# Function-table loads of ScalarE issued by hand in the routed blocks of a four-layer token tower

## The chip, the cores and the metric

The kernel runs on all 8 cores of one Trainium2 chip. Every core runs the same program on its share of the images. The metric is the time on the device, in microseconds, of the slowest core. The engines of a core are called as in the profile: PE (TensorE), PEld (its weight loads), DVE (VectorE), ACT (ScalarE), POOL (GpSimd) and SP (SyncE, which issues the transfers).

## What is computed

64 images become 64 tokens of 64 features each, and four layers of a mixer and a routed feed-forward block follow. Cut to what matters here:

```python
h = _L0_tok_ref(x, W, b)                                  # wavelet maps, resized, projected
h = h + _L0_attn_ref(_layernorm(h), ...)                  # sigmoid gates over pairs of tokens
h = h + _L0_ffn_ref(_layernorm(h), ...)                   # routed: 8 experts, gelu
h = h + _L1_attn_ref(_layernorm(h), ...)                  # softmax attention: exp
h = h + _L1_ffn_ref(_layernorm(h), ...)                   # routed: 8 experts, gelu
h = h + _L2_attn_ref(_layernorm(h), ...)                  # k = exp(clip(..)); sigmoid(r) * wkv / sum_k
h = h + _L2_ffn_ref(_layernorm(h), ...)                   # routed: 8 experts of 256, gelu
h = h + _L3_attn_ref(_layernorm(h), ...)                  # linear attention
h = h + _L3_ffn_ref(_layernorm(h), ...)                   # routed: 16 experts, relu
```

## The kernel before

The first part of the program (wavelets, the first mixer) works on all 64 images on every core. From then on each core keeps only its own 8 images, 512 tokens, in two groups g = 0 and 1 of 256 tokens. This second part, called the routed blocks here, is a sequence of blocks (n, g) with n = 0 to 3; block n means mixer n and the experts of layer n.

All engines walk through the same numbered slots. A planner that runs while the program is built (`plan`) puts each step of each mixer, and each step of the experts, into a slot; every engine then issues its own instructions of that step in that slot. So the order of each engine's instructions is fixed, and engines meet only through semaphores. `blocks_act` is ScalarE's walk: in each slot it first advances the mixers (`a0_act` to `a3_act`) and then, if the slot has an expert step, calls `expert_act`.

One expert step k works on 128 hidden features (of one expert, in layer 1 of two): PE projects up (`expert_up`, L1358, two matmuls), ScalarE applies the gelu with bias and writes it back (`expert_act`, L1385), PE projects down (`expert_down`, L1369, four matmuls), DVE multiplies by the routing weight and adds (L1410). The down projection of a step is issued two slots after its up projection, so PE has the first three up projections behind it when it waits for the first gelu. Layers 0, 1 and 2 use `ACT.Gelu`, layer 3 `ACT.Relu`. Routing of a layer ends with a tanh on ScalarE (`route_tanh`, L1548) that turns the gap between two logits into weights; the expert steps of a layer begin in the slots behind the first group's tanh.

Mixer 1 uses an exponential (L1654) for the softmax. Mixer 2 (`a2_act`) copies the transposed tokens of a group from PSUM in four pieces (L1765, L1766), then, two steps later, waits for the key projection on PE (L1723) and for its clipping on DVE (L1789, semaphore `s_kin`), and takes two exponentials (L1771 of the keys, L1772 of the gate). PE sums the first over the tokens (L1728); DVE multiplies it by the values (L1793), multiplies the sum by one plus the second (L1796), takes the reciprocal (L1799) and multiplies (L1803); PE transposes the result (L1737).

At the end of a mixer the tokens are normalised (DVE L419), transposed by PE (L521), copied by ScalarE rounded to the short format (L532), and DVE writes the rest of the split (L538); then come the router's logits (PE L1516).

ScalarE evaluates a function from a loaded table. No load is written in the program: the build puts one in front of an activation whose function is not in the table loaded last. The helper `load_table(column, function)` (L556, L557) is an activation of one column of a constant into a scratch tile that nobody reads; its purpose is only that such a load is placed there. It stands three times in the program before: sigmoid at the start (L1250), exp in the last part of the first mixer (L1170), gelu ahead of the first expert step of layer 0 (L613).

Of the kernel before, what the change touches and what calls it, by code (L numbers as in the profile page):

```python
# [12 lines left out]
ACT = mybir.ActivationFunctionType  # L13
# [23 lines left out]
def build(nc, a, out):  # L37
    ctx = ExitStack()
    with ctx:
# [507 lines left out]
        def split_tokens_act(s, n, g):  # L547
            b = ring.wait_filled(s, ("tokens", n, g))
            high_act(b, 0, n, g)
# [6 lines left out]
        def load_table(column, function):  # L556
            nc.scalar.activation(TABLE[:, column:column + 1], HALFPOW[:, 0:1], function)  # L557
# [819 lines left out]

        def expert_act(s, k):
            n, g, c = STEPS[k]
            if n == 2 and g == 0 and c == 0:  # L1380
                s.wait_ge(s_b1a, 1)
            if k >= 3:
                s.wait_ge(s_down, k - 2)
            s.wait_ge(s_up, k + 1)
            nc.scalar.activation(HB[:, k % 3, :], PS[:, ZBANKS[k % 3], 0:2 * GC], GELU[n], bias=w[f"b1_{n}"][:, c:c + 1]  # L1385
                                 ).then_inc(s_hact, 1)
# [119 lines left out]
        def copy_bank(s, key, dst):  # L1506
            b = ring.wait_filled(s, key)
            nc.scalar.copy(dst, PS[:, b, 0:GC]).then_inc(ring.drain(key), 1)
# [37 lines left out]
        def route_tanh(s, n, g):  # L1546
            s.wait_ge(route[n]["gap"], g + 1)
            nc.scalar.activation(RV[:, 5, block(g, TJ)], RV[:, 3, block(g, TJ)], ACT.Tanh, scale=0.5).then_inc(route[n]["tanh"], 1)  # L1548
# [16 lines left out]
        def route_copy(s, n, g):  # L1565
            E = NE[n]
            b = ring.wait_filled(s, ("weights", n, g))
            nc.scalar.copy(WT[0:2 * E, MG * (n % 2) + g, :], PS[0:2 * E, b, 0:GC]).then_inc(ring.drain(("weights", n, g)), 1)
# [7 lines left out]
        def tile3(t):  # L1576
            return t.rearrange("p (j e) -> p j e", j=TJ)

        def by_row(t):
            return t.rearrange("p (i b e) -> p b i e", i=TI, b=2)  # L1580
# [125 lines left out]
        def a2_buffers(g):  # L1706
            pairs = lane(2, g)[:, 0:2 * GC].rearrange("p (b n) -> p b n", b=2)
            return (pairs, *(piece(2, g, i) for i in range(1, 6)))
# [50 lines left out]
        def a2_act(s, g):  # L1759
            XPS, RT_, KK, KV, RR, DN = a2_buffers(g)  # L1760
            yield 1
            bank = ring.wait_filled(s, ("x", 2, g))
            for b in range(2):
                src = PS[64 * b:64 * b + 64, bank, 0:GC]
                nc.scalar.copy(XPS[0:64, b, :], src)  # L1765
                ins = nc.scalar.copy(tile3(XPS[64:128, b, :])[:, :, 1:NT], tile3(src)[:, :, 0:NT - 1])  # L1766
            ins.then_inc(ring.drain(("x", 2, g)), 1)
            yield 3
            x = ring.wait_filled(s, ("k", 2, g))
            s.wait_ge(s_kin, g + 1)  # L1770
            nc.scalar.activation(KK, KK, ACT.Exp).then_inc(s_kexp, 1)  # L1771
            nc.scalar.activation(by_row(RR), krv_bank(x)[:, :, :, 64:128], ACT.Exp, scale=-1.0).then_inc(s_rexp, 1)  # L1772
            yield 8
            copy_bank(s, ("r", 2, g), RT_)
            yield 13
            split_tokens_act(s, 2, g)
            yield 15
            route_tanh(s, 2, g)
            yield 17
            route_copy(s, 2, g)  # L1780

        def krv_bank(x):
            return PS[:, x:x + 2, 0:3 * D * TI].rearrange("p b (i m) -> p b i m", i=TI)
# [209 lines left out]
        def blocks_act(s):  # L1993
            running = threads(s, (a0_act, a1_act, a2_act, a3_act), None)
            for t in range(SLOTS):
                if t == SPREAD_AT:
                    images_act(s)
                for thread in running:
                    thread.run(t)
                if t in STEP_IN:  # L2000
                    expert_act(s, STEP_IN[t])
                if t == BASE_AT:
                    own_base_act(s)
                if SPLIT_FROM[0] <= t < SPLIT_FROM[0] + 4:
                    split_quarter_of_3_act(s, t - SPLIT_FROM[0])
# [189 lines left out]
```

## Time and profile before

| what | us |
|---|---|
| time, median of 3 runs (lowest to highest) | 325.23 (324.91 to 327.74) |
| time of the profiled execution | 323.85 |
| its span on the slowest core, core 1 | 322.0 |
| spans of the 8 cores | 314.7 to 322.0 |
| busy: PE 237.3, DVE 204.4, ACT 161.9, POOL 98.6 | of 322.0 |
| table loads on ScalarE | 7, each 1.28 |

The profile is one execution; its span runs from the first to the last instruction on a core, and the time of that execution is a little longer than the span. In a timeline a line gives the start, the busy time, the engine, the line of the program, the operation and, in brackets, how long the engine stood idle in front of it and what ended that. `PEclk` is the clock granted to PE as a share of 2.4 GHz; only 0.5 and 1 occur, and other numbers are means over a stretch in which it changed.

### The profile page before, as it was taken

The page shows a single profiled execution, that of the slowest core. Times are in us where ns is not written, and L with a number is a line of the kernel's source. Part 1 is how long each engine was busy: PE and PEld are TensorE (multiplying, and loading weights), DVE is VectorE, ACT ScalarE, POOL GpSimd, SP SyncE. Part 2 cuts the span into 40 slices and gives each one's busy share as a digit, 9 for nine tenths or more (in the row PEclk, how much of TensorE's full clock was granted, in tenths as well). Part 3 has the DMA queues.
Part 4 walks back from the last instruction along what each step waited for, and adds up shares of the span by engine and source line. Part 5 has one row for each costly group of instructions (what it writes and reads, how often), then busy time and mean ns, then how long its engine had stood idle before and what let it go on. Part 6 is the DMA issues. An engine that isn't in the chain of part 4 may idle for free.

```text
span 322.0 us, 7289 instructions; the slowest of 8 cores (314.7 to 322.0 us)
## 1 busy us (share of the span) xinstructions
PE 237.3 (74%) x2818; PEld 174.2 (54%) x2818; DVE 204.4 (63%) x610; ACT 161.9 (50%) x260; POOL 98.6 (31%) x104
## 2 busy tenths in 40 slices
PE   0365686979597977585866974695669899799793
PEld 0021242676464644242756963584459878677692
DVE  0013146784979998994755786788563645856764
ACT  1010111667958899899735643434244544445351
POOL 7000203354978782986020352001211000001010
PEclk9978799979999989969955897559555999999878
DMA  7999999700000177300313000000000000000000
GB/s 148 249 252 248 253 235 211 181 7 5 18 21 4 35 173 235 96 2 0 134 33 103 0 3 0 1 2 0 1 0 0 2 0 3 1 2 0 3 8 10
DMA packets 11538, 21.57 MB, mean 67 GB/s; under 512 B 7392, under 2 KB 8560, under 8 KB 10352
## 3 DMA queue, kind: packets, MB, share of 16 engines
q1 hardware_dynamic: 11504, 21.10, 26.6%
q8 instruction: 23, 0.38, 0.5%
q14 instruction: 11, 0.09, 0.1%
HBM read 19.65 MB, written 0.39 MB: 62 GB/s over the span
## 4 chain that ended last, share of the span: by engine, by line
PE 37%; DVE 26%; DMA 14%; issue 9%; ACT 9%; POOL 2%; SPq 1%; DVEq 0%; POOLq 0%; ACTq 0%
DMA IMAGES<-in_x 14%; PE PS L1369 10%; PE PS L1358 6%; DVE XT L1052 4%; DVE BIG L1052 3%; ACT XT L1087 2%; PE PS L872 2%; PE PS L1106 2%; DVE XA L369 2%; PE PS L1516 1%; ACT BIG L1087 1%; PE PS L1419 1%; DVE LNS L367 1%; DVE XS L538 1%; DVE XO L1410 1%
## 5 line engine op out<-in xcount | busy, mean ns | idle before, releaser
L1369 PE MATMUL PS<-p_w,BIG 128*128 128x128 f32 x352 | 63.1, 310 | 8.2 <-DVE XO L1410 3.2
L1369 PEld LDWEIGHTS PS<-p_w,BIG 128*128 128x128 f32 x352 | 53.8, 218 | 12.2 <-ACT BIG L1385 10.2
L1385 ACT ACTIVATE BIG<-PS,p_b 128x256 f32<-128x256 f32 x88 | 40.7, 474 | 34.2 <-PE PS L1358 33.4
L1358 PE MATMUL PS<-XS,WSPLIT 128*128 128x256 f32 x176 | 45.6, 360 | 2.1 <-DVE XS L538 2.1
L1087 ACT ACTIVATE BIG<-BIG 128x1408 f32<-128x1408 f32 (+3 forms) x22 | 34.5, 1594 | 10.8 <-DVE BIG L1052 10.8
L1087 ACT ACTIVATE XT<-XT 128x1408 f32<-128x1408 f32 (+3 forms) x22 | 34.4, 1594 | 3.5 <-DVE XT L1052 3.5
L1358 PEld LDWEIGHTS PS<-XS,WSPLIT 128*128 128x128 f32 x176 | 31.1, 229 | 5.3 <-DVE XS L538 2.2
L872 PE MATMUL PS<-IMAGES,p_rowmap 112*32 112x448 f32 x112 | 15.8, 695 | 21.2 <-DMA p_colmap<-in_colmap 13.0
L1052 DVE TENSOR_TENSOR BIG<-p_w,PS 128x1024 f32<-128x1024 f32 (+4 forms) x29 | 29.9, 1063 | 0.5 <-PE PS L1106 0.5
L1106 PE MATMUL PS<-XT,p_w 128*32 128x64 f32 (+7 forms) x512 | 22.3, 315 | 10.1 <-ACT XT L1087 10.0
L1052 POOL TENSOR_TENSOR XT<-p_w,WORK 128x640 f32<-128x640 f32 (+3 forms) x18 | 25.7, 1441 | 10.7 <-PE PS L1106 10.7
L1052 DVE TENSOR_TENSOR XT<-p_w,PS 128x1024 f32<-128x1024 f32 (+3 forms) x26 | 27.7, 1093 | 0.6 <-PE PS L1106 0.6
L391 POOL TENSOR_TENSOR LNS<-LNS,HALFPOW 128x8 f32<-128x8 f32 x5 | 8.7, 1734 | 61.0 <-DVE LNS L382 61.0
L1052 POOL TENSOR_TENSOR BIG<-p_w,WORK 128x640 f32<-128x640 f32 (+3 forms) x15 | 22.8, 1527 | 11.6 <-PE PS L1106 8.4
L414 POOL TENSOR_TENSOR SMALL<-MV,HALFPOW 128x2 f32<-128x2 f32 x10 | 7.0, 701 | 62.0 <-DVE MV L403 62.0
L1106 PE MATMUL PS<-BIG,p_w 128*32 128x64 f32 (+7 forms) x512 | 20.9, 298 | 5.6 <-ACT BIG L1087 5.6
L1106 PEld LDWEIGHTS PS<-XT,p_w 128*32 128x32 f32 x512 | 12.2, 116 | 17.9 <-ACT XT L1087 15.6
L1410 DVE SCALAR_TENSOR_TENSOR HO<-PS,BIG,HO 128x64 f32<-128x64 f32 x64 | 14.4, 278 | 11.0 <-PE PS L1369 10.2
L913 DVE COPY XM<-PS 112x512 f32<-112x512 f32 x8 | 5.5, 688 | 25.1 <-PE PS L882 24.9
L905 ACT COPY BIG<-PS 128x448 f32<-128x448 f32 x4 | 2.1, 533 | 35.5 <-PE PS L872 35.5
L872 PEld LDWEIGHTS PS<-IMAGES,p_rowmap 112*32 112x32 f32 x112 | 3.4, 123 | 29.5 <-DMA p_colmap<-in_colmap 13.0
L1106 PEld LDWEIGHTS PS<-BIG,p_w 128*32 128x32 f32 x512 | 11.5, 111 | 13.9 <-ACT BIG L1087 9.5
(247 smaller groups left out, 437.2 us busy)
## 6 DMA issues: line engine op xcount, KB each, us to landing
IMAGES<-in_x SPq DMA_DIRECT2D x7, 1568.0 KB, 18.3
p_w<-in_w SPq DMA_DIRECT2D x2, 1024.0 KB, 5.5
XT<-in_x SPq DMA_DIRECT2D x1, 1568.0 KB, 21.2
p_w<-in_w SPq DMA_DIRECT2D x2, 544.0 KB, 4.4
LNB<-XA SPq DMA_DIRECT2D x32, 32.0 KB, 4.5
p_w<-in_w SPq DMA_DIRECT2D x3, 256.0 KB, 3.8
p_w<-in_w SPq DMA_DIRECT2D x1, 512.0 KB, 3.5
p_w<-in_w SPq DMA_DIRECT2D x1, 288.0 KB, 3.8
```

The lines of the kernel that those rows point to most:

```text
L369: nc.vector.scalar_tensor_tensor(out=tiles(XC, g) if mid is None else mid, in0=over(stat(st, 0, g, n), n), scalar=-1.0 / D, in1=src, op0=A ...
L391: nc.gpsimd.tensor_tensor(deviation, stat(st, 2, g, n), HALFPOW[:, 0:n], ALU.pow).then_inc(S["rstd"], 1)
L414: nc.gpsimd.tensor_tensor(stat(st, 3, g), MV[:, TJ * g:TJ * g + TJ, 1], HALFPOW[:, 0:TJ], ALU.pow).then_inc(S["rstd"], 1)
L872: ins = nc.tensor.matmul(PS[32 * g:32 * g + 32, b, 0:448], w["rowmap"][:, c, :], images[0:112, 2 * g:2 * g + 2, c, :], start=c == 0, stop= ...
L913: copy(YTS[:, u % 2], PS[0:112, b, :].rearrange("p (i c m) -> p i c m", i=2, c=2)).then_inc(s_yts, 1)
L1052: return tensor_tensor(gate_half(x, half), u, c, ALU.add)
L1087: nc.scalar.activation(GATE[x % 4][:, 0:n], GATE[x % 4][:, 0:n], ACT.Sigmoid).then_inc(s_gate, 1)
L1106: ins = nc.tensor.matmul(score_half(q, half)[32 * g:32 * g + 32], w["w0"][:, k, :], gate[:, p - first + h, par], start=k == 0 and half == ...
L1358: ins = nc.tensor.matmul(PS[:, ZBANKS[k % 3], 0:2 * GC], w1_part(n, low, c), XS[:, g, :], start=low == 0, stop=low == 1)
L1369: ins = nc.tensor.matmul(PS[:, YBANKS[Y_OF[k] % 2], block(j, P)], HB[:, k % 3, block(TI * (j % 2) + j // 2, P)], down_weights(n, c), start ...
L1385: nc.scalar.activation(HB[:, k % 3, :], PS[:, ZBANKS[k % 3], 0:2 * GC], GELU[n], bias=w[f"b1_{n}"][:, c:c + 1]).then_inc(s_hact, 1)
L1410: nc.vector.scalar_tensor_tensor(out=acc, in0=PS[:, YBANKS[Y_OF[k] % 2], block(2 * j + i, D)], scalar=combine_weights(n, g)[:, j, e:e + 1] ...
```

## The change

Two calls of `load_table` are put into ScalarE's program, which issue three more dummy activations. In `expert_act` one for gelu stands in front of the waits of the first expert step of layer 1 and of layer 2. In `a2_act` one for exp stands behind the four copies of the first group, ahead of the step that waits for the keys. No wait, no other instruction and no slot changes. Layer 0, mixer 1 and layer 3 stay as they are.

```diff
         def expert_act(s, k):
             n, g, c = STEPS[k]
+            if n in (1, 2) and g == 0 and c == 0:
+                load_table(1, ACT.Gelu)
             if n == 2 and g == 0 and c == 0:
                 s.wait_ge(s_b1a, 1)
             if k >= 3:
...
                 nc.scalar.copy(XPS[0:64, b, :], src)
                 ins = nc.scalar.copy(tile3(XPS[64:128, b, :])[:, :, 1:NT], tile3(src)[:, :, 0:NT - 1])
             ins.then_inc(ring.drain(("x", 2, g)), 1)
+            if g == 0:
+                load_table(0, ACT.Exp)
             yield 3
             x = ring.wait_filled(s, ("k", 2, g))
             s.wait_ge(s_kin, g + 1)
```

## Rows read from the trace of the kernel before

**Rows 1.** The page, part 4: the last chain's shares by engine.

```profile
PE 37%; DVE 26%; DMA 14%; issue 9%; ACT 9%; POOL 2%; SPq 1%; DVEq 0%; POOLq 0%; ACTq 0%
```

**Rows 2.** Spans and mean granted clock of two cores.

```profile
core 1: 322.0 us, clock 0.848
...
core 3: 321.3 us, clock 0.844
```

**Rows 3.** The chain in order of time, core 1: start, us, what.

```profile
222.83 1.28 ACT L1771
```

**Rows 4.** Timeline of ACT, core 1: start, us, engine, line, operation, [idle before].

```profile
174.74 0.20 ACT L557 ACTIVATE TABLE<-HALFPOW 128x1 f32<-128x1 f32 x1
174.85 0.18 ACT L615 ACTIVATE RV<-RV 64x1 f32<-64x1 f32 x1
...
194.24 1.28 ACT L1654 ACT_TABLE_LOAD   x1
...
206.11 1.28 ACT L1385 ACT_TABLE_LOAD   x1 [0.67 <-PE PS L1358]
207.41 1.20 ACT L1385 ACTIVATE BIG<-PS,p_b 128x256 f32<-128x256 f32 x3
...
222.83 1.28 ACT L1771 ACT_TABLE_LOAD   x1 [1.81 <-DVE XM L1789]
224.13 0.31 ACT L1771 ACTIVATE XM<-XM 128x128 f32<-128x128 f32 x1
...
237.93 1.28 ACT L1385 ACT_TABLE_LOAD   x1 [1.09 <-PE PS L1358]
239.22 1.21 ACT L1385 ACTIVATE BIG<-PS,p_b 128x256 f32<-128x256 f32 x3
```

**Rows 5.** Timeline of PE, core 1.

```profile
211.30 0.47 PE L521 MATMUL PS<-p_I,XO 128*128 128x128 f32 x1
...
239.75 1.22 PE L1369 MATMUL PS<-p_w,BIG 128*128 128x128 f32 x4 [1.07 <-ACT BIG L1385]
...
243.12 0.47 PE L521 MATMUL PS<-p_I,LNB 128*128 128x128 f32 x1
...
244.52 0.77 PE L1358 MATMUL PS<-XS,WSPLIT 128*128 128x256 f32 x2
...
245.80 0.77 PE L1358 MATMUL PS<-XS,WSPLIT 128*128 128x256 f32 x2
...
256.02 0.49 PE L1358 MATMUL PS<-XS,WSPLIT 128*128 128x256 f32 x2
...
256.71 0.48 PE L1358 MATMUL PS<-XS,WSPLIT 128*128 128x256 f32 x2
```

**Rows 6.** Timeline of DVE, core 1.

```profile
210.78 0.86 DVE L1410 SCALAR_TENSOR_TENSOR HO<-PS,BIG,HO 128x64 f32<-128x64 f32 x4
211.78 0.29 DVE L1429 TENSOR_TENSOR HO<-HO,PS 128x128 f32<-128x128 f32 x1
212.18 0.59 DVE L538 TENSOR_TENSOR XS<-PS,XS 64x128 fp32r<-64x128 f32 x2
...
224.07 0.27 DVE L403 BATCH_NORM_AGGREGATE MV<-BN 128x2 f32<-128x9 f32 x2
224.84 0.29 DVE L1793 TENSOR_TENSOR XM<-XM,PS 128x128 f32<-128x128 f32 x1 [0.51 <-ACT XM L1772]
225.32 0.29 DVE L1796 SCALAR_TENSOR_TENSOR XM<-XM,PS 128x128 f32<-128x128 f32 x1 [0.19 <-PE PS L1728]
...
241.33 0.54 DVE L419 TENSOR_SCALAR LNB<-HO,MV,LNS 128x64 f32<-128x64 f32 x2 [1.09 <-POOL LNS L429]
```

**Rows 7.** Timeline of DVE, core 0, at the same place.

```profile
224.62 0.27 DVE L403 BATCH_NORM_AGGREGATE MV<-BN 128x2 f32<-128x9 f32 x2
224.98 0.29 DVE L1793 TENSOR_TENSOR XM<-XM,PS 128x128 f32<-128x128 f32 x1
```

**Rows 8.** Busy time by stretch, core 1: stretch, length, PE, PEld, DVE, ACT, POOL, PEclk, DMA.

```profile
248.00:249.00 1.00, 1.00 (x10) 1.00 (x9) 0.40 (x2) 0.52 (x2) 0.00 (x0) 0.86 0.00 0
```

## The prediction

> **What bounds the kernel now.** I read the page first. Its chain that ended last is PE 37%, DVE 26%, DMA 14%, issue 9% and ACT only 9% [rows 1], so ScalarE is no bound by its busy time; a load of its tables counts only where other engines stand still for it. The spans come next: core 1 is the slowest with 322.0 us, core 3 has 321.3 [rows 2]. The time is that of the slowest core, so I work on core 1 and look at others only where they behave differently. In the chain by time the load in front of the exponential of block 2 stands as a piece of its own, 1.28 us [rows 3]. ScalarE's timeline then shows the three loads that the diff touches, each behind a wait: block 1's first gelu, L1385 (load at 206.11 after 0.67 us idle, gelu at 207.41); block 2's exponential, L1771 (load at 222.83 after 1.81 us idle, exponential at 224.13); block 2's first gelu, L1385 (load at 237.93 after 1.09 us idle, gelu at 239.22) [rows 4]. In all three the engine idled first and loaded afterwards: the wait came to its end, and then the load went into the path. The load of block 1's exponential (L1654, 194.24) has no idle time in front of it [rows 4]: it already runs ahead of its wait, and the diff leaves it alone. The timelines of PE and DVE give what stands behind each site.
>
> **What the change adds.** Three one-column dummy activations, no DMA, no wait, no semaphore. Each draws a load with it, and the load that stood behind the wait becomes needless, because the function is there. So three loads move and none is added. Price of a dummy: the one at 174.74 lasts 0.20 us, but its successor starts at 174.85, after 0.11 us [rows 4]. I take 0.11; 0.20 is the upper bound. The work that hides load and dummy is ScalarE's own idle time ahead of each load, 0.67, 1.81 and 1.09 us. Nothing else is queued there on the engine: the next instruction is the waiting one itself. Were that idle gone, load and dummy would cost 1.39 us on the path.
>
> **Site A, block 1's first gelu.** The idle time began at 206.11 - 0.67 = 205.44. There the load now starts, ends at 206.73, the dummy takes 0.11, and the gelu starts at about 206.86 instead of 207.41: 0.55 us earlier. What was left uncovered is 1.28 + 0.11 - 0.67 = 0.72, so the load is hidden in half only. PE gets the 0.55: its transpose of the next group's tokens (L521) goes from 211.30 to 210.75 [rows 5]; those tokens left DVE before DVE began L1410 at 210.78, so they hold it up by little or nothing. The next stop is DVE. It is busy with L1410 from 210.78 for 0.86 us and then adds the bias (L1429, 0.29 us); only then comes the token split L538, now at 212.18 [rows 6]. With PE and ScalarE 0.55 earlier, L538 starts when DVE is free: 210.78 + 0.86 + 0.04 + 0.29 = 211.97. Gain 0.21, not 0.55. Bounds: 0, if DVE is a little later still, and 0.55. From there to site B all is chained through DVE and PE, and I carry 0.21.
>
> **Site B, block 2's exponential.** The idle began at 222.83 - 1.81 = 221.02; load and dummy are done by 222.41, before the wait ends at 222.83. The exponential gains the full 224.13 - 222.83 = 1.30 us. But the product that uses it (DVE L1793, 224.84) stands in DVE's order behind L403, which ends at 224.07 + 0.27 = 224.34 [rows 6]. So L1793 moves to about 224.36, 0.48 earlier. The exponential's other customer, the running sum on PE, gains the whole 1.30 and no longer holds L1796; L1796 follows L1793 after 0.29 + 0.03 and moves from 225.32 to 224.68 [rows 6]: gain 0.64. That I carry, since reciprocal, product and transpose follow one another from there. Upper bound 1.30. Lower bound from core 0: there L403 ends at 224.62 + 0.27 = 224.89 and L1793 starts at 224.98 already [rows 7], so hardly 0.09 is left at L1793, and at L1796 some 0.2. On such a core VectorE, not the table, is what is late.
>
> **Site C, block 2's first gelu.** The idle began at 237.93 - 1.09 = 236.84. Load until 238.12, dummy 0.11, gelu at 238.25 instead of 239.22: gain 0.97 (0.88 with the full dummy). PE's down projection, which idled, starts at 238.78 instead of 239.75 [rows 5]; its up projections of the first three steps are done just before that. The next outside input is the second group's normalised tokens for L521 at 243.12 on PE; DVE has them at 241.33 + 0.54 = 241.87 [rows 5, 6], and L521 moves to 242.15 only. So nothing takes the 0.97 back, and from here PE alternates between up and down projection.
>
> **The sum.** 0.21 + 0.64 + 0.97 = 1.82 us, of 3.85 us of moved loads. The profiled execution took 323.85 us, its span 322.0 and 1.85 around it; it would take 322.0. The median of the runs, 325.23, lies 1.38 above the profiled one, so I set the same difference against it: 325.23 - 1.82 = 323.4. Core 3, with about 0.2 at site B, would come from 321.3 to 319.9, below core 1's 320.2, so core 1 still sets the end.
>
> **A rule against the change.** The load at 194.24 starts with no idle before it [rows 4]; a wait of the load for the engine to run empty does not show. The Trainium skill, "ScalarE: Activation LUTs", section "What ACT_TABLE_LOAD costs", says otherwise: to the load's 1283 ns comes a drain of about 1380 ns at every switch of set. With that price in front of each moved load the sum would turn into a loss of about 0.9 us (site A -0.83, site C -0.41, site B +0.33); with the row it stays 1.82. The trace agrees with the load's length and not with the drain.
>
> **Rivals.** *The load drains first.* Place: between the previous activation and each moved load. Call its length d. Until now the idle time would have hidden it; moved, it is on the path: site A gains 0.55 - d, site C 0.97 - d, site B keeps 0.64 up to about 1.1. The sum is zero at d = 1.08; above it the change is slower. From rows, d is at least 0 (194.24, no idle) and, if all the idle time of site A was such a drain, 0.67 [rows 4]; at 0.67 the sum is -0.12 + 0.30 + 0.64 = 0.82, or 324.4 us. With the idle time of site C, 1.09, it is about 0; with that of site B, 1.81, it is -1.26 - 0.84 and nothing at B, 327.3 us: this is the case on the other side. Site A speaks against it, since its load started 0.67 us after the activation before it, and 194.24 more so. The rule above is this rival's reason; its 1.38 us give the loss of about 0.9 us, 326.1, named there.
>
> *PE's clock eats it or adds to it.* After site C PE runs at the half clock, 1.2 GHz: step from step 245.80 - 244.52 = 1.28 us, against 256.71 - 256.02 = 0.69 us at 2.4 GHz [rows 5]. On core 1 the clock rose within the slice from 248 to 249, granted 0.86, so at 248.28 [rows 8]. If it rises at the same time whatever PE does, the 1.82 us of work that is now ahead of it run at half clock: 1.82 x (1 - 0.69/1.28) = 0.84 lost, gain 1.0, 324.2 us. Each further us of delay costs 0.46; from 250.4 on the change is slower. The other way, PE's pause in front of the down projection shrinks from 1.07 us to about 0.1 [rows 5], so its unbroken work starts up to 2.7 us sooner; if the rise follows that, it brings up to 2.7 x 0.46 = 1.2 more, 322.2 us.
>
> *The change does not do what it says*: the automatic load stays in front of the gelu although the dummy has just loaded. Then site A loses 0.73, site C 0.33, B is unchanged: 326.3 at most. Against it: behind the dummy at 174.74 no load follows [rows 4].
>
> **How the numbers follow.** Forecast (gains 1.1 to 2.8 at an unmoved clock): 0.66. Clock late, gain 0 to 1.1: 0.16. Clock early, gain above 2.8: 0.10. Clock so late that it is slower: 0.03; drain: 0.03; second load: 0.02. The time is that of the likeliest, 323.4. The range goes up to 325.0, next to no gain, and down to 321.5: the upper bounds of the sites, 0.55 + 1.30 + 0.97 = 2.82, and 0.9 of the clock's 1.2. About 1%, 3.25 us, is what a measurement of this kernel can tell from no change. More than that needs every upper bound and the clock: 0.08. The slower cases end at 326.3 to 327.3, still within 1%; only a clock rise some 9 us late would cost 3.25 us beyond the gain. So 0.03 for slower, 0.89 for same.
>
> **What would show it.** ScalarE's timeline should have the load right behind the tanh (sites A and C) and behind the four copies (B), no load at L1385 and L1771, and at L557 six loads and six dummies instead of three of each; the first gelus 0.55 and 0.97 us sooner after the tanh, the exponential within 0.1 us of its wait's end. L538 behind site A should start without idle time of DVE, L1793 right behind L403. The sum is wrong if a load shows idle time in front of it, if the clock rises at another place of the work after site C, or if the slowest core is one whose L1793 was never late.

## The result, and the profile after

The changed kernel takes 321.71 us (median of 4 runs, 320.9 to 322.17) against 325.07 for the kernel before: a ratio of 0.9896, 95% interval 0.9849 to 0.9943. Run a second time on another occasion it gave 322.46 against 325.57, ratio 0.9917 (0.9879 to 0.9955). So it is faster by 0.8 to 1.0%, 2.7 to 3.4 us, where 1.82 us were forecast.

The page of the changed kernel, its first line and its last chain by engine, to be held against [rows 1]:

```profile
span 320.3 us, 7292 instructions; the slowest of 8 cores (312.9 to 320.3 us)
...
PE 38%; DVE 25%; DMA 14%; ACT 9%; issue 8%; POOL 4%; SPq 1%; POOLq 0%; DVEq 0%; ACTq 0%
```

The shares say nothing of the change: its gains are short against a chain of 320 us, and the slowest core is another one than before. The spans of two cores of the same execution, against [rows 2], say why the total is a poor ruler here:

```profile
core 1: 315.8 us, clock 0.852
...
core 5: 320.3 us, clock 0.838
```

Core 5 is not slower in the edited part. It ended its first tanh of block 1 at 207.60 us, core 1 at 203.85; up to there nothing was edited, and over all cores and executions of this study that point lies anywhere between 197.7 and 209.5 us. In these two kernels the rest of a core's time varies by only 0.8 to 0.9 us from core to core. I therefore compare one stretch on each of the eight cores: from the end of that tanh (L1548; L1550 in the changed kernel) to the end of DVE's last instruction. Before it is 112.68 to 113.59 us, median 112.73; after, 108.95 to 109.73, median 109.42; in the second profile of the changed kernel 108.95 to 109.72. No core overlaps. The edited part gained 3.3 to 3.5 us.

ScalarE's groups that load tables, core 1 of the changed kernel (line, operation, count, busy us, mean ns, idle before):

```profile
L557 ACT ACT_TABLE_LOAD x6 | 7.7, 1283 | 0.9 <-PEq L2189 0.8
L1656 ACT ACT_TABLE_LOAD x1 | 1.3, 1283 | 0.0
```

Seven loads of 1283 ns as before; six of them now at dummies, the seventh the one that already ran ahead of its wait. No load stands at a gelu any more. The timeline of ACT on core 1 shows the three sites, against [rows 4]:

```profile
203.65 0.20 ACT L1550 ACTIVATE RV<-RV 128x2 f32<-128x2 f32 x1 [2.10 <-DVE RV L455]
203.88 1.28 ACT L557 ACT_TABLE_LOAD   x1
205.17 0.20 ACT L557 ACTIVATE TABLE<-HALFPOW 128x1 f32<-128x1 f32 x1
205.28 1.19 ACT L1387 ACTIVATE BIG<-PS,p_b 128x256 f32<-128x256 f32 x3
...
219.09 0.26 ACT L1768 COPY XM<-PS 64x126 f32<-64x126 f32 x1
219.36 1.28 ACT L557 ACT_TABLE_LOAD   x1
220.66 0.20 ACT L557 ACTIVATE TABLE<-HALFPOW 128x1 f32<-128x1 f32 x1
222.00 0.31 ACT L1775 ACTIVATE XM<-XM 128x128 f32<-128x128 f32 x1 [1.14 <-DVE XM L1793]
...
235.29 0.20 ACT L1550 ACTIVATE RV<-RV 128x2 f32<-128x2 f32 x1 [0.37 <-DVE RV L455]
235.51 1.28 ACT L557 ACT_TABLE_LOAD   x1
236.81 0.20 ACT L557 ACTIVATE TABLE<-HALFPOW 128x1 f32<-128x1 f32 x1
236.91 1.19 ACT L1387 ACTIVATE BIG<-PS,p_b 128x256 f32<-128x256 f32 x3
```

Each load starts 0.01 to 0.03 us after the instruction before it ends, and where nothing holds it up (sites A and C) the instruction behind a dummy starts 0.10 to 0.11 us after the dummy did. At sites A and C (block 1's and block 2's first gelu) the wait for PE is over by then and the gelu follows at once; at site B the load and its dummy are done 1.1 us before the exponential may start. The timeline of DVE on the same core shows what the gains met, against [rows 6]:

```profile
209.20 0.85 DVE L1412 SCALAR_TENSOR_TENSOR HO<-PS,BIG,HO 128x64 f32<-128x64 f32 x4
210.19 0.29 DVE L1431 TENSOR_TENSOR HO<-HO,PS 128x128 f32<-128x128 f32 x1
210.51 0.59 DVE L538 TENSOR_TENSOR XS<-PS,XS 64x128 fp32r<-64x128 f32 x2
...
221.60 0.29 DVE L1793 TENSOR_SCALAR XM<-PS 128x128 f32<-128x128 f32 x1 [1.12 <-PE PS L1725]
...
223.64 0.26 DVE L403 BATCH_NORM_AGGREGATE MV<-BN 128x2 f32<-128x9 f32 x2
223.82 0.25 DVE L1797 TENSOR_TENSOR XM<-XM,PS 128x128 f32<-128x128 f32 x1
223.98 0.28 DVE L1800 SCALAR_TENSOR_TENSOR XM<-XM,PS 128x128 f32<-128x128 f32 x1
224.29 0.95 DVE L1803 RECIPROCAL XM<-XM 128x128 f32<-128x128 f32 x1
```

PE at site C hardly stands idle ahead of the down projection any more; the bracket of [rows 5] with 1.07 is gone, and 0.08 us are left (237.42 after 235.69 + 1.65):

```profile
235.69 1.65 PE L1358 MATMUL PS<-XS,WSPLIT 128*128 128x256 f32 x6
237.42 1.22 PE L1369 MATMUL PS<-p_w,BIG 128*128 128x128 f32 x4
```

And the clock granted to PE rises at another place of the work. Core 1, the slice in which it rose (the 1.00 row is what follows), against [rows 8]:

```profile
239.00:240.00 1.00, 1.00 (x7) 0.88 (x6) 0.01 (x1) 0.62 (x2) 0.92 (x3) 0.74 0.00 0
240.00:248.00 8.00, 7.24 (x61) 6.84 (x61) 5.44 (x28) 4.75 (x12) 1.00 (x3) 1.00 0.01 2
```

It rose at 239.52, 2.6 us after the first gelu of block 2, where on core 1 it had taken 9.1 us before. The same stretch cut into legs, two cores before and two after (core 3 is like five of the eight before; after, cores 1, 3, 5, 6 are like core 1 from the gelu of block 2 on, and 2, 4, 7 like core 0):

```
leg, us                                     before c1  before c3   after c1  after c0
first tanh of block 1 -> its first gelu          1.97       1.97       1.43      1.42
-> keys clipped (DVE, ahead of exp)             15.32      16.20      16.61     15.78
-> exponential                                   1.40       1.40       0.11      0.11
-> reciprocal                                    1.51       1.51       2.29      1.89
-> end of first tanh of block 2                 11.19      11.20      11.20     11.04
-> first gelu of block 2                         2.39       2.39       1.42      1.42
-> end of DVE's last instruction                79.81      78.02      75.89     77.73
sum                                            113.59     112.68     108.95    109.39
```

The loads are the third, fourth and sixth legs and the first with the second. What the forecast didn't have is chiefly in the last leg and, on core 0, in the second.

### The profile page after: what moved, and what is told of

Same layout as the page of the kernel before. It is cut to its first block, busy times and chain, and to the rows that moved or that the text cites. A ratio compares the mean times of both kernels' runs of the same rounds, so it can differ in the third digit from the quotient of the medians.

```text
span 320.3 us, 7292 instructions; the slowest of 8 cores (312.9 to 320.3 us)
## 1 busy us (share of the span) xinstructions
PE 238.2 (74%) x2818; PEld 175.9 (55%) x2818; DVE 205.0 (64%) x610; ACT 162.4 (51%) x263; POOL 98.6 (31%) x104
## 4 chain that ended last, share of the span: by engine, by line
PE 38%; DVE 25%; DMA 14%; ACT 9%; issue 8%; POOL 4%; SPq 1%; POOLq 0%; DVEq 0%; ACTq 0%
DMA IMAGES<-in_x 14%; PE PS L1369 9%; PE PS L1106 4%; PE PS L1358 4%; ACT XT L1087 3%; DVE XT L1052 3%; PE PS L872 2%; POOL LNS L391 2%; PE PS L1147 1%; PE PS L956 1%; ACT BIG L1087 1%; DVE XA L369 1%; PE PS L1120 1%; PE PS L1518 1%; PE PS L957 1%
## 5 line engine op out<-in xcount | busy, mean ns | idle before, releaser
L1369 PE MATMUL PS<-p_w,BIG 128*128 128x128 f32 x352 | 61.9, 306 | 6.6 <-DVE XO L1412 3.2
L1369 PEld LDWEIGHTS PS<-p_w,BIG 128*128 128x128 f32 x352 | 52.8, 214 | 10.4 <-ACT BIG L1387 8.6
L1358 PE MATMUL PS<-XS,WSPLIT 128*128 128x256 f32 x176 | 43.9, 349 | 2.1 <-DVE XS L538 2.1
L1358 PEld LDWEIGHTS PS<-XS,WSPLIT 128*128 128x128 f32 x176 | 29.7, 219 | 5.3 <-DVE XS L538 2.2
L1106 PE MATMUL PS<-BIG,p_w 128*32 128x64 f32 (+7 forms) x512 | 21.6, 304 | 4.4 <-ACT BIG L1087 4.3
```

Of the source, the lines that this page charges most:

```text
L1106: ins = nc.tensor.matmul(score_half(q, half)[32 * g:32 * g + 32], w["w0"][:, k, :], gate[:, p - first + h, par], start=k == 0 and half == ...
L1358: ins = nc.tensor.matmul(PS[:, ZBANKS[k % 3], 0:2 * GC], w1_part(n, low, c), XS[:, g, :], start=low == 0, stop=low == 1)
L1369: ins = nc.tensor.matmul(PS[:, YBANKS[Y_OF[k] % 2], block(j, P)], HB[:, k % 3, block(TI * (j % 2) + j // 2, P)], down_weights(n, c), start ...
```

## The experiments

Two theories on the extra 1.5 to 2 us. Theory 1: PE's pause ahead of the down projection at site C (1.07 us, [rows 5]) is what had kept the clock at its lower level of 1.2 GHz; without it the clock rises sooner. Theory 2: the clock follows the time at which the work arrives, from all three sites together. Profiles of eight cores are compared by the stretch above, and by the time from block 2's first gelu to the clock's rise (worked out from slices of one us: where a slice was granted 0.74, the clock was up for its last 0.48 us). A fast or slow stretch is a time in which the clock stayed at its upper or lower level.

```
kernel        stretch, median (range)    rise after block 2's first gelu, us, by core
before        112.73 (112.68 to 113.59)  7.7 to 9.1 on 8
a_only        113.31 (112.50 to 114.88)  7.7 to 9.1 on 8
b_only        112.34 (108.70 to 113.06)  6.8 to 9.6 on 8
ab            110.44 (108.58 to 112.94)  6.6 to 8.5 on 8
c_only        108.83 (107.27 to 109.96)  2.0 to 3.4 on 7, 7.0 on 1
after         109.42 (108.95 to 109.73)  2.4 to 2.6 on 4, 7.4 to 7.5 on 4
after_again   109.27 (108.95 to 109.72)  2.4 to 2.6 on 6, 7.5 to 7.6 on 2
behind_exp    108.92 (107.62 to 110.21)  2.0 to 2.9 on 5, 7.8 on 3
fill          112.66 (109.22 to 112.73)  2.2 to 2.4 on 3, 7.7 to 8.0 on 5
busy_mixers   112.97 (109.95 to 113.04)  3.8 on 1, 7.5 to 8.0 on 7
late_fill     108.03 (107.51 to 108.25)  2.5 to 2.6 on 4, 7.4 to 7.7 on 4
```

### One load alone: block 2's gelu

```diff
-            if n in (1, 2) and g == 0 and c == 0:
+            if n == 2 and g == 0 and c == 0:
                 load_table(1, ACT.Gelu)
...
-            if g == 0:
-                load_table(0, ACT.Exp)
```

> Only the load ahead of block 2's first gelu is moved. Over the eight cores, from the end of the first tanh of block 1 to VectorE's last instruction (median 112.7 us before, 109.4 with the whole change): theory 1, PE's pause in front of the down projection is what held the clock down, expects 109.7 to 111.8: 0.97 at the gelu, and a stretch from that gelu to the end of 75.9 to 77.8 instead of 78.1, with the clock's rise sooner than 7.7 us after the gelu on at least some cores. Theory 2, the clock follows the time at which the work arrives, from all three sites together, expects 111.8 and the stretch unchanged at 78.1.

Ratio 0.9896 (0.9804 to 0.9988), and the stretch is the shortest of the single edits, 108.83. The gelu came 0.97 us sooner, as reckoned (2.39 to 1.42 us after the tanh). PE on core 0, and the slice in which the clock rose:

```profile
236.06 1.65 PE L1358 MATMUL PS<-XS,WSPLIT 128*128 128x256 f32 x6
237.79 1.22 PE L1369 MATMUL PS<-p_w,BIG 128*128 128x128 f32 x4
```

```profile
239.00:240.00 1.00, 1.00 (x9) 0.88 (x7) 0.26 (x2) 0.61 (x2) 0.57 (x2) 0.87 0.00 0
```

The pause is down to 0.08 us, and the clock rises at 239.26, 2.0 us behind the gelu at 237.28. On seven cores of eight it rises early, after 2.0 to 3.4 us. This is more than theory 1's best case (107.3 on two cores against 109.7): on seven cores a slow stretch of 3.4 to 6.8 us that every core of the kernel before had some 97 us after the first tanh is gone too, which neither theory had foretold; `late_fill` below comes back to it. Beside this load the other two bring nothing that shows: the stretch is 109.42 and 109.27 with all three.

### The other two loads without that one

```diff
-            if n in (1, 2) and g == 0 and c == 0:
+            if n == 1 and g == 0 and c == 0:
                 load_table(1, ACT.Gelu)
```

> The loads ahead of block 1's first gelu and of block 2's exponential are moved, the one ahead of block 2's first gelu is not. Theory 1 (PE's pause at block 2's first gelu) expects the stretch from that gelu to the end unchanged, 78.1 us (79.8 on a core with a long late slow stretch), and 111.7 to 112.2 from the first tanh to the end: 0.08 from the gelu of block 1 and 0.5 to 0.9 from the exponential. Theory 2 (all sites together set the clock) expects the stretch at 76 to 77.8 here too, and 109.5 to 111.5 to the end.

Ratio 0.989 (0.9772 to 1.0008), which is not clear of no change. PE's pause is as before, core 0:

```profile
242.11 1.65 PE L1358 MATMUL PS<-XS,WSPLIT 128*128 128x256 f32 x6
244.83 1.22 PE L1369 MATMUL PS<-p_w,BIG 128*128 128x128 f32 x4 [1.07 <-ACT BIG L1387]
```

The clock rises 6.6 to 8.5 us after the gelu on all eight cores, none early: that is theory 1's forecast. On four cores the stretch is 112.2 to 112.9, so the two loads bring 0.4 where the clock moves at the same places as before (112.24 against 112.68). On the other four it is 108.6, which theory 1 did not foretell: there the clock stays up for 10 us across site B instead of 3.4 or 6.8 and the late slow stretch is missing. So the clock has several such places, and site C is only one.

### The kernel before, its pause filled

```diff
-            for low in range(2):
+            for low in (0, 1) * (3 if (n, g, c) == (2, 0, 2) else 1):
                 ins = nc.tensor.matmul(PS[:, ZBANKS[k % 3], 0:2 * GC], ...
```

> The kernel before, all loads where they were, with the third up projection of block 2's first group issued three times over (the same values into the same bank), so that PE works where it paused for 1.07 us ahead of the first down projection. The gelus are as late as before. Theory 1 expects the pause gone (under 0.2 us), the clock's rise sooner and the stretch from the first gelu to the end at 75.9 to 77.8 us, although nothing is issued sooner. Theory 2 expects 78.1 there and no change of the time.

Ratio 0.9954 (0.9898 to 1.001), not clear of no change either. No load was moved and the gelu is no sooner (2.38 to 2.39 us after the tanh). PE on core 1 and its clock:

```profile
236.69 2.50 PE L1358 MATMUL PS<-XS,WSPLIT 128*128 128x256 f32 x10
239.41 1.22 PE L1369 MATMUL PS<-p_w,BIG 128*128 128x128 f32 x4 [0.22 <-ACT BIG L1385]
```

```profile
241.00:242.00 1.00, 1.00 (x8) 0.88 (x6) 0.71 (x3) 0.62 (x2) 0.84 (x3) 0.86 0.00 0
```

On three cores the clock rises 2.2 to 2.4 us after the gelu and the last leg takes 75.4 to 75.5 us instead of 78; on five it rises at 7.7 to 8.0 as before and nothing is gained. With the pause open it never happened: 32 cores in before, `a_only`, `b_only` and `ab`, all 6.6 us or more. Theory 2 can't explain these three cores, since here nothing arrives sooner at site C. Theory 1 is shown in so far as the pause can hold the clock; that its absence is enough is not true. The three early cores are those whose fast stretch from some 12 us after the first tanh on lasted 6.8 us, and on the five others it lasted 3.4, so an earlier move of the clock goes with the later one; what sets the earlier one stays open.

### All loads further ahead

```diff
@@ a1_act, a2_act: behind the exponentials of the second group
+            if g == MG - 1:
+                load_table(1, ACT.Gelu)
@@ expert_act
-            if n in (1, 2) and g == 0 and c == 0:
-                load_table(1, ACT.Gelu)
```

> All loads moved further: the gelu table is loaded right behind the second group's exponential in mixer 1 and in mixer 2, ahead of the tanh too, and the exponential's as in the change. The gelus should start 0.02 us after their inputs, 0.72 us sooner than with the change at block 1 and 0.3 sooner at block 2. If VectorE bounds site A and PE's up projections site C, as read from the trace of the changed kernel, only about 0.1 us is left and the time is that of the change within 0.5 us (109.3 from the first tanh to the end). If ScalarE still bounds, 0.3 to 1.0 less.

Ratio 0.9905 (0.9856 to 0.9955), no better than the change. The gelus start when their inputs are there, 0.68 us after the tanh at site A and 1.11 at C instead of 1.42 at both:

```profile
206.92 0.20 ACT L1548 ACTIVATE RV<-RV 128x2 f32<-128x2 f32 x1 [2.10 <-DVE RV L455]
207.80 1.33 ACT L1385 ACTIVATE BIG<-PS,p_b 128x256 f32<-128x256 f32 x3 [0.68 <-PE PS L1358]
```

On four cores the second group's tanh stays 9.1 us behind the first, as with the change: what the gelu gains, DVE's order takes. On the four others it is 8.7 to 8.9 us, and there the clock is up for 3.4 us from 4.2 to 4.5 us after the first tanh on, as on no core of the other ten runs. PE's pause at site A is gone in this kernel; it is 1.05 us before and 0.49 with the change. PE and the clock, core 1:

```profile
208.36 1.20 PE L1369 MATMUL PS<-p_w,BIG 128*128 128x128 f32 x4
```

```profile
212.00:214.00 2.00, 0.78 (x5) 0.59 (x5) 1.80 (x8) 0.52 (x2) 0.00 (x0) 1.00 0.00 0
```

The stretch is 107.6 to 110.2, median 108.92, within the spread of the clock's places. So loads moved still further show no gain in time.

### Each of the first two sites alone

`a_only` keeps only the gelu of block 1, `b_only` only the exponential. Each was run once (326.12 and 324.17 us), so there is no ratio, only the stretch on eight cores.

> Only the load ahead of block 1's first gelu is moved. VectorE bounds what follows, so of the 0.55 us at the gelu 0.08 should be left at the token split, and the stretch from the first tanh of block 1 to the end is 112.6 us on cores whose clock rises and falls where it did before (112.7). If the pause of PE at this site counts for the clock, the fast stretch that begins about 12 us after the tanh is longer than 3.4 to 6.8 us on some cores, and the end up to 1 us sooner; if only the exponential's pause counts, it is not.

> Only the load ahead of block 2's exponential is moved. From the clipped keys to the reciprocal 2.0 us (fast clock) or 2.4 (slow clock) instead of 2.9. If PE's pause ahead of the running sum is what ends the fast stretch there, that stretch lasts about 10 us on some cores, as with the whole change, and those cores end near 109 us after the first tanh or earlier; the others 112.2 to 112.3. If the other sites do it, every core has 112.2 to 112.8.

`a_only`: the gelu comes 0.54 us sooner, and the stretch is 112.50 and 112.57 on the two cores whose clock moves as on most cores before (112.68): 0.1 us. Three others have 113.4 to 113.5 with a late slow stretch of 6.8 us, as cores 1 and 7 before; the last three (113.2 twice and 114.9) had no fast stretch ahead of site B at all. No core rises early. That this pause does not count is not shown by it, as PE's pause at site A shrinks only to 0.49 us; where it is gone, in `behind_exp`, the clock rises there on four cores.

`b_only`: 112.29 to 112.40 on four cores, so 0.3 to 0.4 at the end; two more have 113.1 without a fast stretch ahead of site B, and one 112.0 with a later one. From the clipped keys to the reciprocal it takes 2.41 us (2.00 where the clock is up) instead of 2.91. Only on one core, core 2, did the fast stretch last 10.2 us, and the whole stretch is 108.70 there. PE's pause ahead of the running sum is 0.46 us on it, where PE runs at the upper clock and is done sooner, 0.05 to 0.06 on the seven others, and 1.33 to 1.74 before:

```profile
225.76 0.49 PE L1728 MATMUL PS<-XM,p_cum 128*128 128x128 f32 x2 [0.46 <-ACT XM L1773]
```

So the pause is short on all eight cores, and its absence is not enough for the long fast stretch. That the load at B makes it possible is what the counts say: over 10 us on 15 of the 56 cores of the seven runs with that load moved, on none of the 32 of `before`, `a_only`, `c_only` and `fill`.

### Matmuls into the pauses of the mixers

The changed kernel with a product of identities ahead of PE's waits, six places of this kind:

```diff
+            x = ring.claim(pe, ("w", 2, g))
+            keep_busy(x)
             ring.wait_drained(pe, ("k", 2, g))
-            x = ring.claim(pe, ("w", 2, g))
```

> The changed kernel, and PE multiplies the identity by itself into the bank that it has just claimed, ahead of its waits in mixers 1 and 2 (scores, exponentials, values, product, logits), where it paused for 0.4 to 2.4 us. If PE's pauses hold the clock down between the first tanh of block 1 and block 2, most of that stretch is granted 0.9 or more instead of 0.5 to 0.65, and it is 109.4 to the end minus 2 to 5 us. If the clock does not listen to these pauses, or the extra matmuls delay the real ones by more than the waits, 109.4 to 112.

A miss: ratio 0.9975 (0.994 to 1.001), stretch 112.97. The filler itself waits 0.89 us for DVE, so PE still pauses, and then it stands in front of the real product (L1594 is the filler, core 0):

```profile
224.54 0.79 PE L1594 MATMUL PS<-p_I 128*128 128x128 f32 x2 [0.89 <-DVE XM L1807]
225.13 0.63 PE L1744 MATMUL PS<-XM,p_toep 128*128 128x128 f32 x2
```

The leg from group 1's clipped keys to block 2's tanh grew from 5.52 to 6.34 us, and the clock in it stayed at half. Together with the gelu of block 2, which starts 1.57 us after its tanh instead of 1.42, some 1.1 us are lost on every core up to there; the rest of the 3.6 us by which the stretch is longer goes with where the clock rises and falls. Filler that is not over by the end of the wait has a price. PE has no pause at site C in this kernel either, and the clock rises early on one core of eight.

### The change once more

> The changed kernel once more, for its ratio on this chip and for eight more cores: 109.0 to 109.7 us from the first tanh to the end, in the two groups of before (clock rising 2.5 or 7.5 us after block 2's first gelu). Were the early rise an accident of that one execution, some cores would be back at 111 to 112.

Ratio 0.9917, stretch 108.95 to 109.72: the first result was no accident. Now six cores rise early and two late. In both executions the late cores are exactly those on which the clock stayed up for 10 us across site B; the early ones had 3.4 us there or no fast stretch.

### A late pause filled

In the changed kernel PE pauses twice in block 3, waiting for DVE, and the clock falls on all cores, core 1:

```profile
295.53 0.68 PE L1369 MATMUL PS<-p_w,BIG 128*128 128x128 f32 x4 [1.18 <-DVE XO L1412]
...
297.21 0.89 PE L1369 MATMUL PS<-p_w,BIG 128*128 128x128 f32 x4 [0.76 <-DVE XO L1412]
```

```profile
296.00:302.00 6.00, 5.24 (x29) 4.59 (x29) 3.27 (x16) 1.21 (x3) 0.00 (x0) 0.72 0.00 1
```

It fell at 297.56 and rose at 300.96. The edit repeats two up projections ahead of those waits:

```diff
-            for low in range(2):
+            for low in (0, 1) * {(3, 1, 2): 5, (3, 1, 3): 3}.get((n, g, c), 1):
```

> The changed kernel, with two up projections of block 3's second group issued five and three times over (same values, same bank), so that PE works through its pauses of 1.19 and 0.76 us about 91 and 94 us after the first tanh of block 1. If such pauses hold the clock, the slow stretch of 3.4 us that every core has from 93.7 us on is gone, as on seven cores of the kernel with one load moved, and it is 107.3 to 108.3 us to the end instead of 109.0 to 109.7. If the clock falls there all the same, it is 109 to 110, and the extra matmuls have at best cost nothing.

Ratio 0.9813 (0.9743 to 0.9882), 319.87 us: the fastest kernel of the study. Against the kernel before it is clearly faster; against the change the ratios' intervals still touch, and it is the stretch that tells them apart. Core 1 with it:

```profile
299.39 1.65 PE L1358 MATMUL PS<-XS,WSPLIT 128*128 128x256 f32 x12
301.30 0.68 PE L1369 MATMUL PS<-p_w,BIG 128*128 128x128 f32 x4 [0.26 <-DVE XO L1412]
301.74 0.95 PE L1358 MATMUL PS<-XS,WSPLIT 128*128 128x256 f32 x6
302.99 0.68 PE L1369 MATMUL PS<-p_w,BIG 128*128 128x128 f32 x4 [0.30 <-DVE XO L1412]
```

```profile
300.00:304.00 4.00, 3.45 (x28) 3.10 (x28) 3.34 (x19) 1.40 (x3) 0.00 (x0) 1.00 0.00 0
```

The pauses shrink to 0.26 and 0.30 us, PE does no useful thing more, and the clock stays up on all eight cores (the stretch 107.51 to 108.25, no core above the best of the change). That PE's pauses of about 1 us can take the clock away is shown here: open it fell on all 16 cores of `after` and `after_again`, filled on none of 8. They don't always take it. Over the ten runs in which they are open the clock stays up through them on 18 of 80 cores, seven of these in `c_only`, where the late slow stretch is missing for a reason that no run shows. Core 0 of `c_only`, PE and clock:

```profile
295.91 0.68 PE L1369 MATMUL PS<-p_w,BIG 128*128 128x128 f32 x4 [1.19 <-DVE XO L1412]
...
297.60 0.68 PE L1369 MATMUL PS<-p_w,BIG 128*128 128x128 f32 x4 [0.77 <-DVE XO L1412]
```

```profile
295.00:300.00 5.00, 3.32 (x24) 2.81 (x24) 3.98 (x21) 1.63 (x5) 0.00 (x0) 1.00 0.00 0
```

The Trainium skill, "TensorE: Matmul & The Clock Gate", section "A second HAM failure mode: psum-queue depth-cycling", tells of a kernel whose PE paused shortly between groups of matmuls, often enough to send the clock back and forth between its two levels. The changed kernel and this one agree as far as they go: 1.18 and 0.76 us of pause with one fall and rise, 0.26 and 0.30 without; the rows of `c_only` show that two such pauses need not be enough.

## Why the prediction was right or wrong

**What the change does.** As foretold: three loads moved, none added, the dummy priced at 0.11 us and measured at 0.10 to 0.11. The rival of a second load did not occur.

**The drain.** The rival that the load first waits for the engine to run empty falls: the three moved loads begin 0.01 to 0.03 us after the instruction before them, and so do those of `behind_exp`. The Trainium skill, "ScalarE: Activation LUTs", section "What ACT_TABLE_LOAD costs", has a drain of about 1380 ns at each switch. The trace has its 1283 ns seven times and not the drain, and here the measurement decides.

**Site A.** The gelu gained 0.54, as reckoned (0.55). Of it 0.08 was left at the token split, not 0.21: L538 came 6.66 us after the tanh, 6.74 before. The term was mis-sized in one step, "211.97": I let the bias addition follow L1410 after 0.04 us, as the neighbours did. In [rows 6] it stands 0.14 behind, and it still does (210.19 after 209.20 + 0.85). The program makes it wait for the last result of L1410 itself (`s_scaled`) besides the matmuls of PE.

**Site B.** The exponential starts 0.11 us behind the clipped keys instead of 1.40, a gain of 1.29 against 1.30. That DVE's order would catch most of it was right, but the catch was too hard: I had L1793 behind L403's end and L1796 0.32 behind it. Without a wait in between both overlap what is ahead of them, L1797 begins 0.08 before L403 ends, and L1800 0.16 behind that. The gain at the reciprocal is 0.5 us on a core whose clock is low there (forecast 0.2) and 0.9 where it is high (forecast 0.64).

**Site C.** 0.97 foretold, 0.97 measured, on every core; PE's down projection follows after 0.08 us.

**The sum, and the step that failed.** The three terms as measured make 0.1 + 0.5 or 0.9 + 0.97 = 1.6 to 2.0 us, against 1.82. The failed step is the one above them: "Forecast (gains 1.1 to 2.8 at an unmoved clock): 0.66". The clock did not stay. The rival "clock early" had the right mechanism for part of the cores, PE's pause at site C, and the experiments show it: early rises on 30 of 56 cores with that pause gone or filled, on none of 32 with it open. Its bound of 1.2 us was too low and its chance of 0.10 too small: the last leg is 2.1 us shorter on early cores. The late cores, four of eight in the first profile of the change, gain as much by a way that no rival had: the longer fast stretch across site B gives them 0.8 us up to the clipped keys and 0.2 behind the reciprocal, beyond the 0.9 counted above, and the last leg 0.3. I had counted the half-speed steps between the old and the new rise, which are some 5 us apart, as 2.7.

**The rest.** The range of 321.5 to 325.0 holds 321.71, at its lower edge, because the upper bounds of the sites and the clock had been put into it. That the late cores stay inside it as well is luck, since their gain stands in none of its terms. "Faster by over 1%" got 0.08, and with 1.04% and 0.83% the result lies on that line. That core 1 would set the end was wrong: the core with the longest unedited front does.

## What to carry to other kernels

A function's load belongs behind the last use of the table before it, in time in which ScalarE has nothing to do; how much that is worth is read at the next consumer, and here two of three gains were partly taken by DVE's order. Where PE runs at its lower clock, ask of every wait that goes whether it was the pause that kept the clock there: the same 0.97 us was worth 3.9 us of the median stretch on the kernel with that load alone. And if a part of the program ahead of the edit scatters by 10 us, compare the edited stretch on all cores, not the total.

## What the runs showed of the hardware that was not expected

Work that PE repeats for nothing made the kernel faster: six repeated pairs, which cut 1.9 us of pauses to 0.56, brought the median stretch from 109.3 or 109.4 to 108.0 us. Another filler, which outlasted its waits in the mixers, cost about 1.1 us directly. The cores of one execution take different clocks through the same instructions (early or late rise, 2.5 or 7.5 us after the same gelu), and which core does which changes from one execution to the next. In `after`, `after_again` and `late_fill` it goes with an earlier move: the ten late cores are those whose clock had stayed up for 10 us across site B, the fourteen others rise early. What sets that earlier move, no run settles.
